# FFN1: expert 0's token weights are spread half by half between the first products, and GpSimd's second product waits for the first low part

### Which function is being tuned?

```python
probs = softmax(x @ router_w.T)
w = top_p_weights(probs, 0.9)          # 0 for experts beyond the top 90%
out = zeros_like(x)
for e in range(8):
    g = silu(x @ gate_w[e].T)          # 512 inner features
    u = x @ up_w[e].T
    y = g * u @ down_w[e].T
    out = out + y * w[:, e:e + 1]
```

### What does the change do?

The spreading of half 0's weights moves from behind `gate_up(3)` to behind `gate_up(2)`; half 1's stays behind `gate_up(3)`. ScalarE copies half 0's spread weights after silu 2; half 1's copy moves behind the first `m_ghi`, and silu 3 behind the copy of the transposed weights. GpSimd's second product (k = 1) waits until VectorE has written the first `m_glo`.

```diff
--- before.py
+++ after.py
@@ -1710,14 +1710,19 @@
                     m = pe.matmul(PS[:, 0, 8 * t:8 * t + 8], x1_t[:, c, P * t:P * t + P], rw_sb[:, c, :],
                                   start=c == 0, stop=c == NC - 1)
             m.then_inc(s_rm, 1)
-            for k in range(1, HEAD):
+            for k in range(1, HEAD - 1):
                 gate_up(pe, k)
             pe.wait_ge(s_rs, RSTEPS)
-            for hf in range(2):
-                for i in range(4):
-                    m = pe.matmul(PS[:, hf, P * i:P * i + P], r_w[:, 4 * hf + i, 0:1].broadcast_to([P, P]), ident[:],
-                                  start=True, stop=True)
-                m.then_inc(s_w1m, 1)
+            Router.spread(pe, 0)
+            gate_up(pe, HEAD - 1)
+            Router.spread(pe, 1)
+
+        @staticmethod
+        def spread(pe, hf):
+            for i in range(4):
+                m = pe.matmul(PS[:, hf, P * i:P * i + P], r_w[:, 4 * hf + i, 0:1].broadcast_to([P, P]), ident[:],
+                              start=True, stop=True)
+            m.then_inc(s_w1m, 1)
 
         @staticmethod
         def turn_weights(pe):
@@ -1733,10 +1738,12 @@
             act.activation(r_e[:], r_x[:], ACT.Exp).then_inc(s_rs, 1)
             for k in range(HEAD - 1):
                 silu(act, k)
-            for hf in range(2):
-                act.wait_ge(s_w1m, hf + 1)
-                act.activation(wb1[:, 0, HALF * hf:HALF * hf + HALF], PS[:, hf, :], ACT.Copy).then_inc(s_w1a, 1)
-            silu(act, HEAD - 1)
+            Router.keep_spread(act, 0)
+
+        @staticmethod
+        def keep_spread(act, hf):
+            act.wait_ge(s_w1m, hf + 1)
+            act.activation(wb1[:, 0, HALF * hf:HALF * hf + HALF], PS[:, hf, :], ACT.Copy).then_inc(s_w1a, 1)
 
         @staticmethod
         def keep_weights(act):
@@ -1811,7 +1818,7 @@
                        .then_inc(s_y1, 1)
 
             for k in range(NK1 + 1):
-                if HEAD <= k < NK1:
+                if HEAD - 1 <= k < NK1:
                     silu(act, k)
                 if k == NK1 - 1:
                     keep_sums(0)
@@ -1821,6 +1828,8 @@
                     if j >= 3:
                         act.wait_ge(s_f1d, j - 2)
                     act.activation(m_ghi[:, j % 3, :], m_g[:, j % 2, :], ACT.Copy).then_inc(s_f1h, 1)
+                if k == 1:
+                    Router.keep_spread(act, 1)
                 if k == 2:
                     Router.keep_weights(act)
                 e, r = divmod(k, 2 * I1)
@@ -1855,6 +1864,8 @@
                     pool.wait_ge(s_w1a, r // I1 + 1)
                 if e and r == 0:
                     pool.wait_ge(s_w1i[e], 16)
+                if k == 1:
+                    pool.wait_ge(s_f1l, 1)
                 if r == 0 and 1 <= e and e + 2 < E1:
                     load_expert(pool, e + 2)
                 pool.wait_ge(s_f1s, k + 1)
```

### What did one profiled run look like?

How to read it: one execution, slowest core, us unless ns; L and a number is a source line. 1 busy time by engine, 2 the same in 40 slices (tenths; PEclk the granted TensorE clock), 3 DMA queues, 4 the chain that set the end, 5 groups by cost and what they waited for, 6 DMA issues and landing times.

```text
span 922.8 us, 14092 instructions
## 1 busy us (share of the span) xinstructions
PE 852.3 (92%) x5196; PEld 556.7 (60%) x5196; DVE 580.8 (63%) x880; ACT 462.6 (50%) x898; POOL 358.2 (39%) x448
## 2 busy tenths in 40 slices
PE   7879999999889999998999999989799999999994
PEld 5623333333568677776644433367588888888883
DVE  5679999994376777766466777445444444445444
ACT  4127888888565646632035666744233333433423
POOL 3121214420024554434345355321336555555622
PEclk9959999999999999999659999999899999999998
DMA  8776730200002000000974000000430111010001
GB/s 241 152 194 141 125 64 19 71 1 2 1 1 94 0 1 1 1 1 17 261 121 114 30 2 3 2 2 1 161 137 19 50 69 69 1 69 1 1 1 45
DMA packets 23208, 52.73 MB, mean 57 GB/s; under 512 B 5372, under 2 KB 9660, under 8 KB 21860
## 3 DMA queue, kind: packets, MB, share of 16 engines
q0 software_dynamic: 11040, 31.27, 13.5%
q1 hardware_dynamic: 11956, 20.50, 8.0%
q10 hardware_dynamic: 144, 0.07, 0.0%
HBM read 40.25 MB, written 13.66 MB: 58 GB/s over the span
## 4 chain that ended last, share of the span: by engine, by line
PE 68%; DVE 15%; ACT 6%; issue 4%; DMA 3%; POOL 2%; SPq 0%; ACTq 0%; DVEq 0%; POOLq 0%
PE PS L554 38%; PE PS L848 10%; PE PS L830 9%; DVE mx L923 6%; PE PS L799 5%; ACT pt L889 3%; DVE stats L332 2%; PE PS L804 1%; DVE f_g L1332 1%; PE PS L818 1%; DMA wraw<-in_w_attn 1%; ACT g_hi L1240 1%; PE PS L811 1%; DVE x_res L388 1%; PE PS L1128 1%
## 5 line engine op out<-in xcount | busy, mean ns | idle before, releaser
L923 DVE TENSOR_REDUCE mx<-PS 128x2 f32<-128x1024 f32 (+1 forms) x224 | 246.7, 1109 | 41.4 <-PE PS L804 18.9
L889 ACT ACTIVATE pt<-PS 128x512 f32<-128x512 f32 x448 | 222.8, 549 | 90.4 <-PE PS L830 90.4
L1845 DVE TENSOR_TENSOR m_glo<-m_g,m_ghi 128x512 fp32r<-128x512 f32 x64 | 84.2, 1316 | 128.2 <-ACT m_ghi L1823 128.2
L848 PE MATMUL PS<-pt,vaug 128*32 128x256 f32 (+1 forms) x1664 | 140.3, 387 | 2.0 <-ACT o_t L898 0.7
L1863 POOL TENSOR_TENSOR m_sw<-m_s,wb 128x512 f32<-128x512 f32 x64 | 82.6, 1292 | 136.9 <-ACT m_s L1685 116.8
L1685 ACT ACTIVATE m_s<-PS 128x512 f32<-128x512 f32 x64 | 38.2, 598 | 161.9 <-PE PS L554 161.4
L830 PE MATMUL PS<-q_t,k_t 64*128 64x512 f32 x448 | 109.2, 483 | 8.7 <-ACT pt L889 6.2
L799 PE MATMUL PS<-k_t,q_t 64*128 64x512 f32 (+1 forms) x448 | 98.4, 436 | 8.3 <-DVE mx L923 7.3
L830 PEld LDWEIGHTS PS<-q_t,k_t 64*128 64x128 f32 x448 | 43.2, 188 | 103.1 <-ACT pt L889 83.6
L554 PE MATMUL PS<-xhi,w_hi 128*128 128x512 f32 x256 | 100.4, 392 | 0.1
L554 PE MATMUL PS<-xlo,w_hi 128*128 128x512 f32 x256 | 100.3, 392 | 0.0
(11 more groups left out here) (236 smaller groups left out, 1469.1 us busy)
## 6 DMA issues: line engine op xcount, KB each, us to landing
stage<-in_w_f POOLq DMA_DIRECT2D x7, 1536.0 KB, 7.1
wb<-scr_w SPq DMA_DIRECT2D x7, 512.0 KB, 6.4
k_t<-scr_k POOLq DMA_DIRECT2D x6, 512.0 KB, 6.6
stage<-in_w_f POOLq DMA_DIRECT2D x6, 512.0 KB, 3.9
k_t<-scr_k POOLq DMA_DIRECT2D x8, 256.0 KB, 4.9
scr_k<-parts SPq DMA_DIRECT2D x8, 256.0 KB, 3.5
q_t<-scr_q POOLq DMA_DIRECT2D x8, 256.0 KB, 7.7
q_t<-scr_q POOLq DMA_DIRECT2D x4, 512.0 KB, 6.2
```

What stands on the lines that cost most here:

```text
L848: m = pe.matmul(PS[32 * j:32 * j + 32, 7, lo - 256 * half:256], vaug[:, kt, w:w + 32], pt[:, s % 4, par, lo:hi], start=kt == 0, stop=s + 1 ...
L889: act.activation(pt[:, s % 4, par, q0:HALF], PS[:, 4 + (2 * s + par) % 3, q0:HALF], ACT.Exp, scale=0.25).then_inc(s_e, 1)
L923: dve.tensor_reduce(mx[:, u % 4, qt:qt + 5:4, kh], PS[:, 2 * (n % 2):2 * (n % 2) + 2, 0:w], AX.X, ALU.max).then_inc(s_max, 1)
L1845: dve.tensor_tensor(m_glo[:, k % 3, :], m_g[:, k % 2, :], m_ghi[:, k % 3, :].bitcast(F32), ALU.subtract)\
```

### What were the times without the change?

| what | value |
|---|---|
| median of 3 runs (lowest, highest) | 920.75 us (920.48, 923.64) |
| the profiled execution: its own time, its span | 924.49 us, 922.8 us |
| TensorE matmul busy | 852.3 us, 92% of the span |
| TensorE busy from 700 to 800 us, and from 800 to 880 us | 100.00 of 100 us, 80.00 of 80 us |
| `gate_up(2)` ends, `gate_up(3)` starts | 644.49 us |
| the two ScalarE copies into `wb1` | start 648.29 and 649.19 us, 0.60 us each |
| first `m_g`, first `m_ghi` | 0.69 us, 0.63 us |
| the transposes of `turn_weights` | start 657.98 us, 1.17 us |
| first matmul of `down(1)` | starts 658.88 us |
| granted TensorE clock, 649.00 to 651.00, 653.00 to 658.20, 659.20 to 663.20 us | 1.00, 0.50, 1.00 |
| granted TensorE clock, 633.00 to 637.30 (router logits), 639.00 to 641.00 us | 1.00, 0.50 |

### What was predicted before the run?

FFN1 was taken as bound by TensorE, with a hole only at its start. The second down product starting 5.3 us earlier, less 0.5 us for the clock, gave 4.8 us off: 915.9 us, range 914.3 to 918.2.

### Faster or slower?

Faster: a run takes 0.72% less time than it did.

The kernel took 915.45 us (median of 10 runs, 913.53 to 919.6), against 922.7 us for the kernel before, timed beside it (median of 10, 920.27 to 925.63). The ratio is 0.9928, 95% interval 0.9906 to 0.9951: 4.5 to 8.7 us less. The profiled execution took 919.6 us (span 917.9; before 924.49 and 922.8).

A forecast was written before the change was run, and what follows sets the result against it.

The forecast's parts named there:

- TensorE bounds the stretch behind, so an earlier start arrives whole: FFN1: TensorE is busy without a gap from 659 to 880 us, so the gain at its start stays.
- The late silu 3: Behind the copy of the turned weights, silu 3 ends near 654.5 us; gate_up(5) needs it only at about 659.
- The hole closes from two sides: TensorE's 6.13 us wait before down(0): earlier spreading and an undisturbed first m_glo (0.69, not 3.39) start down(0) 5.4 us earlier.
- the weights are ready when the third products end: Start of FFN1: the weights are ready at 643.75 us, but the spreading starts only at 647.21.
- The second down product 5.3 us earlier: down(1) starts at 653.6 us instead of 658.88, behind the second m_glo, which follows GpSimd's third product.
- Half a microsecond taken off for a stretch at half clock: From 649.2 to 653.6 us TensorE is partly idle; a 0.50 clock may take back up to 1.4 us, 0.5 taken off.
- The way to a loss: Spreading before gate_up(3) lowers the clock over it (2.7 us) and down(0) to gate_up(4) (some 4): about 922 us; slower 0.03.
- Why the first low part was slow: First m_glo takes 3.39 us, undisturbed 0.69: it starts while GpSimd multiplies and ends just behind GpSimd's products 3 and 4.

### Why was the prediction right, and where it was not?

**The main cause.** TensorE starts the second down product 5.14 us earlier, counted from the end of the third gate and up products (14.42 us before, 9.28 after, 9.18 in a second trace of the kernel after), and from there to the end both kernels take the same 263.9 us. The larger part comes without GpSimd's wait: with only the earlier spreading of half 0's weights and the new places of silu 3 and of half 1's copy, this stretch took 10.65 us (3.77 less; the kernel 916.5 us, ratio 0.9941). There the first down product started 3.89 us earlier, by 2.71 us from the earlier first copy and 1.20 us from a first low part of 2.19 us instead of 3.39, over which GpSimd ran one product and not two, silu 3 being late. With GpSimd's wait alone the stretch took 13.06 us (1.36 less; 921.01 us, ratio 0.9987, interval 0.9972 to 1.0003).

**TensorE bounds the stretch behind, so an earlier start arrives whole.** Right. From 670 to 700 us both traces have TensorE busy for 30.00 us with 134 matmuls. The late silu 3 cost nothing either, as forecast: from 654 to 662 us TensorE is busy for 8.00 us.

**The hole closes from two sides.** Right in both terms. The first copy of the spread weights starts 1.20 us behind the third gate and up products instead of 3.80, since the fourth ones no longer stand ahead of it; the first low part takes 0.69 us instead of 3.39, since GpSimd starts no product over it. 2.60 + 2.70 = 5.30 us, and the first down product started 5.28 us earlier (forecast 5.4). TensorE's last wait there was for the copy of half 1's weights, which ended at 650.12 us, 0.07 us behind the low part; the forecast had these two 0.2 us apart, in the same order. One reading did not always hold: that the weights are ready when the third products end. In the first trace of the kernel after TensorE waited 0.32 us for them (in that execution the second gate and up products ran at full clock and it came there sooner); in the second trace it did not wait.

**The second down product 5.3 us earlier.** It was 5.14 and 5.24 in two traces. The forecast had the new waits in it: the second weighted product, held back by the wait, makes TensorE wait 0.46 us ahead of the transposes and 0.64 us ahead of the second down product. They use up what the full clock saves on the first down product (from its first matmul to what follows it took 2.69 us at half clock, and 1.47 us at full clock in the kernel before with its hole filled by matmuls that nobody reads), so that the step between the two down products is 3.76 us, where it was 3.62.

**Half a microsecond taken off for a stretch at half clock.** This step failed. The clock was at 1.00 all through the new waits in both traces of the kernel after, although TensorE stood idle three times (0.71, 0.46 and 0.64 us in the first). A half clock does show without GpSimd's wait: 0.50 from 647 to 649 us, behind a hole of 2.21 us. And it has a price: with that hole filled by matmuls that nobody reads, the stretch to the second down product took 9.22 us instead of 10.65; with the hole of the kernel before filled in this way, 13.16 instead of 14.42. The Trainium skill, "TensorE: Matmul & The Clock Gate", section "HAM oscillation — how this bites in real kernels", describes a loop in which TensorE waits for a transfer after each block of matmuls and starts the next block throttled. The trace of the spreading alone agrees in kind: 0.50 behind a 2.21 us wait, here for VectorE.

**The way to a loss.** It had the spreading in front of the fourth gate and up products lower the clock over them, and again behind, and end at about 922 us. It did not come: the clock was 1.00 from 644 to 662 us, and from 639 to 656 us in the second trace. Its price was uneven, too: it put 2.7 us on 12 matmuls and 4 us on 24, where the same rate gives 5.4.

**Why the first low part was slow.** The forecast said that it starts while GpSimd multiplies, and ends behind GpSimd's products. The end is right, the start is not: it began at 651.75 us, when GpSimd was issuing a transfer (651.40 to 652.07 us), 0.34 us ahead of GpSimd's third product (652.09). The runs show three sizes: 0.69 us with GpSimd idle, 2.19 us with one product started over it, 3.39 us with two. Both lengthened ones ended 0.56 to 0.57 us behind GpSimd's last product. The transfer is not needed for it: with the wait alone the collision moved to the second low part, which started at 654.46 us, 0.9 us after the end of GpSimd's issue, beside products from 653.60 to 656.11 us, and took 2.21 us; half of what the first down product had gained was lost again. The Trainium skill, "SBUF — State Buffer", section "Who interferes with whom", says that a VectorE instruction with two inputs in SBUF contends with a GpSimd instruction that reads SBUF, and one with at most one such input, outside VectorE's 2-port modes, does not. The traces agree: `m_glo`, which reads `m_g` and `m_ghi`, is stretched; `m_g`, which reads PSUM and `m_sw`, took 0.69 us in the middle of a GpSimd product.

**The size of the whole.** The forecast was 4.8 us off 920.75, which gives 915.9. The medians, timed side by side, are 922.7 and 915.45: 7.25 us, with an interval of 4.5 to 8.7 that holds the 5.14 us of the traces. That the forecast time lies 0.45 us from the measured one is in part luck: the kernel before was timed 1.95 us slower this time, and the timed gain was 2.4 us more than forecast, which nearly cancel. What the forecast left out is that the identical program ahead of the change doesn't take the same time twice: the first gate and up products started at 631.80 us in one trace of the kernel after and at 625.61 us in the other.

### What carries over to other kernels?

Where TensorE waits for a chain that runs over several engines, ask first what stands on TensorE ahead of the chain's first piece: moving half of a 2 us broadcast in front of 2.7 us of independent matmuls brought the chain's first piece forward by 2.6 to 2.7 us here. A wait that keeps two engines from colliding pays in full only where the collision does not come back one step later (alone it saved 2.70 us and lost 1.34 again), so follow it for two steps. A change of some microseconds is read between landmarks in the trace (here to 0.1 us) when the whole time varies by 5.

### What did the runs show that was not expected?

The part of the program ahead of FFN1 is the same in all seven traces, and took 630.96 us (before), 631.80 (after), 630.13 (GpSimd's wait alone), and 625.61 (after, once more), 626.46 (the earlier spreading alone), 625.65 and 626.22 us (the two kernels with filled holes). Two groups, some 5 us apart, and the kernel after stands in both. Its two traces are 0.97 us apart at 444 us, where TensorE starts the matmuls ahead of the second attention, 3.28 us at the attention's first row maxima (457.56 and 454.28 us), 6.22 us at the fifth (489.64 and 483.42) and 6.20 us at the last (594.23 and 588.03): nearly all of it comes up in the attention's start. The windows of the first trace of the kernel after:

```profile
460.00:480.00 20.00, 18.67 (x90) 8.25 (x91) 12.08 (x17) 7.00 (x16) 8.45 (x20) 0.50 0.61 102
480.00:500.00 20.00, 18.61 (x145) 8.23 (x145) 11.94 (x23) 9.66 (x28) 8.53 (x22) 0.85 0.57 115
```

And of its second trace:

```profile
460.00:480.00 20.00, 19.16 (x111) 8.48 (x110) 11.83 (x18) 9.01 (x23) 8.89 (x20) 0.62 0.88 136
480.00:500.00 20.00, 17.93 (x160) 8.07 (x160) 13.44 (x25) 11.35 (x33) 10.83 (x28) 1.00 0.38 106
```

The same kernel at 0.50 and 0.85, or at 0.62 and 1.00, of full clock. This may be the rest of the timed differences (3.3 us for the kernel before with its hole filled, whose traced stretch gives 1.26, and 7.25 for the change, whose stretch gives 5.14), if the executions of one kernel fell more often in one group than those of the other. That is not shown: no experiment was made on what decides between the two.

The collision has an order that was not expected either. Without GpSimd's wait the low part started at 644.52 us, while GpSimd was issuing a transfer (644.19 to 644.86) and before its next product started (644.88). Still the product took its usual 1.27 us and the low part 2.19: by these times, which are rough for GpSimd, being first did not help VectorE.
